# First experts of a four-layer block: every token through eight experts, or rows sorted by each token's two choices

## Chip, cores and metric

One core of a Trainium2 chip. The metric is the time on the device of one execution, in microseconds (us): the median of the runs. Five engines run side by side, each with its own queue: TensorE (PE, with PEld for its weight loads), VectorE (DVE), ScalarE (ACT), GpSimd (POOL) and SyncE (SP, which issues plain DMAs). They meet at semaphores.

## The reference

Images are embedded into 64 x 37 = 2368 tokens of 256 numbers, pass a state-space layer, a first expert layer (two of eight experts for each token, and a shared one), attention, and a second expert layer (one of eight). All float32. The part that matters:

```python
scores = sigmoid(x @ gate_weight.T);  sfc = scores + gate_bias
# the better group of four experts, in it the two best: topk_idx
topk_w = 2.5 * w / (w.sum(-1) + 1e-20)          # w: the two scores
cw = zeros((T, 8)).at[arange(T)[:, None], topk_idx].add(topk_w)
h = einsum('th,eih->tei', x, up_weights)         # 8 experts, 128 hidden each
r2 = maximum(h, 0) ** 2
routed = einsum('tei,ehi,te->th', r2, down_weights, cw)
sh = maximum(x @ shared_up.T, 0)                 # 512 hidden
return routed + sh * sh @ shared_down.T          # added to the residual h
```

`x` is the layer norm of the residual `h`, and attention reads the layer norm of the sum.

## The kernel before

Tokens lie in columns (hF: 2 halves x 128 partitions x 2368 columns), in eight chunks of 296 (CH) or nineteen tiles of 128 (TT, the last of 64). The whole kernel runs in one go; each stage is written out for every engine, and the order of an engine's instructions is the order in the file.

The stage in question begins when the state-space layer's output is added to h (pe_down, lines 1296 to 1319). Its layer norm and the gate's logits follow, three chunks deep; the logits are turned into rows (line 508) and copied (2134). DVE chooses the two experts and weighs them (2136 to 2160). PE meanwhile runs the shared expert for two chunks (pe_shared, 568). Then the weights are turned back (515), written to DRAM and read as a broadcast over partitions by SP (sp_gates, 698), so that every expert has a gate per column.

pe_moe (592), act_moe (632) and dve_moe (652) run the rest: for each chunk eight experts, and from the third chunk also the four pieces of the shared one. A piece is an up product into one of three PSUM banks (pe_up, 555), relu on ACT (643), gate and square on DVE (677, 683), and a down product that adds into the chunk's bank (619). At a chunk's end DVE adds the bank to h (692). The layer norm for attention of chunk c-1 lies between the pieces of chunk c: mean (402 or 405), centring (443), square (427), fold of the halves (458), variance (416), logarithm and exponential (434, 437), scaling (464).

The second expert layer, at the end, already works on sorted rows. POOL scatters each token's row of 514 words to a slot of its expert in DRAM (1083); SP reads tiles of 128 slots (982); PE turns a tile (1541), multiplies it with its expert's weights (1559, 1570); ACT and DVE copy that expert's weights to a fixed place, with the expert's number read into a register (1870, 2401); the results go out by an indirect DMA (1091). Its scatter's first part works on tokens 0 to 1663 while attention still ends.

SP's queue in between: up0, dn0 and w1 are loaded when the state-space layer ends (959 to 963), w2 once its gated output is done (965), then the gates. POOL's queue is empty from 418 us to attention's spreading of keys (1071).

Of the kernel before, what the change touches and what calls it, by code (L numbers as in the profile page):

```python
# [12 lines left out]
P = 128  # L13
NI, L = 64, 37
NP = L - 1
T = NI * L
IC = 8
CH = IC * L
NCH = NI // IC
# [26 lines left out]
EF = 2  # L46
# [16 lines left out]
NOBODY = 1 << 30  # L63

# [42 lines left out]
def build(nc, small, dense, patches, w_lin, a_rows, up0, dn0, w1, w2, b1, b2, gates_dram, slots,  # L107
          rows_dram, delta_dram, late_rows, late_delta, h_dram, gate_dram, out):
    with ExitStack() as ctx:
# [137 lines left out]

        a_off[0] = 0
# [60 lines left out]
        HALVED = {"scan": 0, "attn": NCH, "moe1": 2 * NCH}  # L309
# [23 lines left out]
        MOE = {}  # L333
        for ph in ("moe0",):
            MOE[ph] = {n: sem(f"{ph}_{n}") for n in
                       ("logits", "logits_copied", "logits_turned", "shared_up", "shared_relu",
                        "shared_hid", "route", "routeT", "cwT_first", "cwT", "gates_first", "gates_out", "gates_in0", "gates_in1",
                        "up", "relu", "hid", "down", "h", "gate1", "lg", "exp")}
# [48 lines left out]
        def rows_scattered(n, end):  # L387

            return 16 * len([t for t in range(end) if t % NR // 2 == n and t != EARLY])
# [6 lines left out]
        def pe_mean(pe, s, c, bank, deep=1):  # L396
            h = hF0 if s == "scan" else hF
            if s in HALVED:
                pe.wait_ge(LN["halved"], 2 * (HALVED[s] + c) + 1)
            pe.wait_ge(LN["centered"], LN_FROM[s] + c + 3 - deep)  # L400
            if s in HALVED:
                nc.tensor.matmul(ps[:, bank, 0:CH], ones[:], hsum, start=True, stop=True).then_inc(LN["mean"], 1)
                return
            for k in range(HALVES):
                mm = nc.tensor.matmul(ps[:, bank, 0:CH], ones[:], h[:, k, ds(c * CH, CH)],
                                      start=(k == 0), stop=(k == HALVES - 1))
            mm.then_inc(LN["mean"], 1)

        def pe_var(pe, s, c, j, bank, deep=1):
            if s in HALVED:  # L410
                pe.wait_ge(LN["halved"], 2 * (HALVED[s] + c) + 2)
            else:
                pe.wait_ge(LN["squared"], LN_FROM[s] + c + 1)
# [99 lines left out]
        WB = [0, 5, 6, 7, 0]  # L513

        def pe_turn_weights(pe, s, n_route, weights):

            pe.wait_ge(s["route"], n_route)
            for t in range(TT):
                if t == 16:
                    pe.wait_ge(s["cwT_first"], 1)  # L520
                mm = nc.tensor.transpose(ps[0:E8, WB[t // 4], (t % 4) * P:(t % 4 + 1) * P],
                                         weights[:, t, :], ident)
                if t % 4 == 3 or t == TT - 1:
                    mm.then_inc(s["routeT"], 1)

        def copy_weights(eng, copy, s, b, done):

            n = min(512, TP - b * 512)
            eng.wait_ge(s["routeT"], b + 1)
            copy(cwT[:, b * 512:b * 512 + n], ps[0:E8, WB[b], 0:n]).then_inc(done, 1)  # L530

# [12 lines left out]

        def piece(c, j, nt):

            if isinstance(c, int) and c < 2:
                return c * E8 + j, (c * E8 + j) % 3
            skipped = 2 * (nt - E8)
            return c * nt + (j - skipped), (j - skipped) % 3  # L550

        def pieces(c, nt):
            return E8 if isinstance(c, int) and c < 2 else nt
# [14 lines left out]
        def pe_shared(pe, s, up_w, dn_w, begun=0):  # L568

            for g in range(2 * 4 + 2):  # L570
                if begun <= g < 8:
                    pe_shared_up(pe, s, up_w, g)
                if g >= 2:
                    g -= 2
                    pe.wait_ge(s["shared_hid"], g + 1)
                    for m in range(HALVES):
                        nc.tensor.matmul(ps[:, 1 + 2 * (g // 4) + m, 0:CH],
                                         dn_w[:, E8 + g % 4, m * P:(m + 1) * P], hid2[:, g % 3, :],
                                         start=(g % 4 == 0), stop=False, skip_group_check=True)

        def act_shared(act, s):
            for g in range(8):
                act.wait_ge(s["shared_up"], g + 1)
                nc.scalar.activation(hid[:, g % 3, :], ps[:, 5 + g % 3, 0:CH],
                                     ACT.Relu).then_inc(s["shared_relu"], 1)
                act.wait_ge(s["shared_relu"], g + 1)

                nc.scalar.activation(hid2[:, g % 3, :], hid[:, g % 3, :],
                                     ACT.Square).then_inc(s["shared_hid"], 1)


        def pe_moe(pe, s, ln, nt, up_w, dn_w):
            pe.wait_ge(s["cwT"], 4)
            pe.wait_ge(s["cwT_first"], 1)

            def norm_mean(c):
                pe.wait_ge(LN["logvar"], LN_FROM[ln] + c + 2)
                pe_mean(pe, ln, c, 0)

            def step(c, cj, on):  # L600
                if not on(0):
                    return
                n = pieces(c, nt)
                for j in range(n + 2):
                    if on(1) and j == 5:
                        norm_mean(c - 1)
                    if on(1) and j == 9:
                        pe_var(pe, ln, c - 1, 1 - cj, 0)
                    if j < n:
                        g, b = piece(c, j, nt)  # L610
                        pe.wait_ge(s["relu"], g + 1)
                        pe_up(up_w, j * P, ds(c * CH, CH), 5 + b).then_inc(s["up"], 1)
                    if j == 0:
                        pe.wait_ge(s["h"], c + 1)
                    if j >= 2:
                        g, b = piece(c, j - 2, nt)
                        pe.wait_ge(s["hid"], g + 4)
                        for m in range(HALVES):
                            mm = nc.tensor.matmul(ps[:, 1 + 2 * cj + m, 0:CH],  # L619
                                                  dn_w[:, j - 2, m * P:(m + 1) * P], hid2[:, b, :],  # L620
                                                  start=(j == 2 and n == nt), stop=(j == n + 1),
                                                  skip_group_check=True)
                mm.then_inc(s["down"], 1)

            staged(pe, step, 1)
            return norm_mean

        def act_exp(act, ready, done, sign):
            act.wait_ge(ready, 1)
            nc.scalar.activation(sc[:], lg[:], ACT.Exp, scale=sign).then_inc(done, 1)  # L630

        def act_moe(act, s, ln, nt):
            act.sem_inc(s["relu"], 3)

            def step(c, cj, on):
                if not on(0):
                    return
                n = pieces(c, nt)
                for j in range(n):
                    g, b = piece(c, j, nt)  # L640
                    act.wait_ge(s["up"], g + 1)
                    act.wait_ge(s["hid"], g + 1)
                    nc.scalar.activation(hid[:, b, :], ps[:, 5 + b, 0:CH],  # L643
                                         ACT.Relu).then_inc(s["relu"], 1)
                    if on(1) and j == 6:
                        act_square(act, ln, c - 1, 1 - cj)
                if on(1):
                    act_rstd(act, ln, c - 1, 1 - cj, 0)

            staged(act, step, 1)  # L650

        def dve_moe(dve, s, ln, nt):
            dve.sem_inc(s["hid"], 3)
            dve.sem_inc(s["h"], 2)

            def step(c, cj, on):
                if not on(0):
                    dve_center(dve, ln, c - 1, 0)
                    dve_fold(dve, ln, c - 1, 1 - cj)
                    dve_scale(dve, ln, c - 1, 1 - cj)  # L660
                    return
                gates_in = s["gates_in0" if cj == 0 else "gates_in1"]
                start = isinstance(c, int) and c == 0
                if start:
                    dve.wait_ge(s["gates_first"], 16)
                else:
                    dve.wait_ge(gates_in, (c - cj) * 8 + 16)
                for j in range(pieces(c, nt)):
                    if start and j == EF:
                        dve.wait_ge(gates_in, 16)  # L670
                    g, b = piece(c, j, nt)


# [1883 lines left out]
```

## Time and profile before

| | us |
|---|---|
| median of 3 runs (1020.41 to 1030.2) | 1030.07 |
| the profiled execution | 1023.47 |
| its span, first to last instruction | 1021.7 |

| engine | busy us | share of the span |
|---|---|---|
| PE | 884.9 | 87% |
| DVE | 688.1 | 67% |
| ACT | 504.9 | 49% |
| POOL | 288.9 | 28% |

The profile is one execution, with every instruction's start and length. Busy shares are means over stages that differ; which wait ends last has to be read stage by stage. In the trace's chain of waits one follows the end back from what released it. The granted clock of PE has two levels, 2.4 GHz (shown as 1.00) and 1.2 GHz (0.50); a stretch shows their mean.

### The profile page before, as it was taken

The numbers are of one execution on the slowest core, as the hardware profiler recorded it, in microseconds if no ns is written. First come the engines' busy times: TensorE is split into PE (matmuls) and PEld (weight loads), VectorE is DVE, ScalarE is ACT, GpSimd is POOL, SyncE is SP. The second block draws the span as 40 slices with busy tenths as digits, with TensorE's granted clock in tenths as the row PEclk, the third lists the DMA queues.
The fourth block names the chain that finished last, engine by engine and source line by source line (L and its number), as shares of the span: only waits on it lengthen the run. The fifth ranks groups of instructions, "written<-read, shape, count | busy, mean of one in ns | idle before, by whom it ended". The sixth has DMA issues, their size and how long they took to land.

```text
span 1021.7 us, 17736 instructions
## 1 busy us (share of the span) xinstructions
PE 884.9 (87%) x6041; PEld 592.8 (58%) x6041; DVE 688.1 (67%) x1190; ACT 504.9 (49%) x954; POOL 288.9 (28%) x357
## 2 busy tenths in 40 slices
PE   7997587778878876799899999989999999759996
PEld 5773444333334332346677777747666666449996
DVE  3553888898989999754455544437777778555553
ACT  1226677888889885243222222234444444334442
POOL 4942803333233322000000000034445542242222
PEclk9997759998899999999999999978999999779998
DMA  6382678654212213850411111000000000163331
GB/s 255 105 279 119 212 247 257 165 158 111 53 36 60 57 38 113 356 237 11 139 56 48 47 47 47 0 1 2 1 2 1 0 1 2 62 212 95 93 104 35
DMA packets 96407, 98.67 MB, mean 97 GB/s; under 512 B 64462, under 2 KB 81743, under 8 KB 94800
## 3 DMA queue, kind: packets, MB, share of 16 engines
q1 hardware_dynamic: 93600, 90.44, 28.2%
q0 software_dynamic: 2736, 7.30, 1.9%
q8 instruction: 42, 0.69, 0.3%
q14 instruction: 29, 0.24, 0.1%
HBM read 71.04 MB, written 39.18 MB: 108 GB/s over the span
## 4 chain that ended last, share of the span: by engine, by line
PE 58%; DVE 19%; issue 11%; ACT 8%; DMA 3%; SPq 0%; ACTq 0%; DVEq 0%; POOL 0%; POOLq 0%
PE ps L557 9%; PE ps L619 9%; DVE mem L2084 6%; PE ps L1559 5%; PE ps L1115 4%; PE ps L1570 4%; PE ps L1445 3%; PE ps L1379 3%; PE ps L1233 3%; DVE mem L2068 2%; ACT mem L1680 2%; PE ps L1401 2%; PE ps L1141 1%; PE ps L416 1%; PE ps L1193 1%
## 5 line engine op out<-in xcount | busy, mean ns | idle before, releaser
L1071 POOL TENSOR_TENSOR mem<-mem 128x296 f32<-128x296 f32 x128 | 88.1, 723 | 346.0 <-ACT mem L1776 312.5
L1680 ACT ACTIVATE mem<-ps 128x512 f32<-128x512 f32 x288 | 155.1, 615 | 24.9 <-PE ps L1193 17.8
L1048 POOL TENSOR_SCALAR mem<-mem,sm 128x16 f32<-128x16 f32 x148 | 98.6, 687 | 185.4 <-PE ps L1233 185.4
L1193 PEld LDWEIGHTS ps<-mem 64*128 64x128 bf16 x1140 | 63.0, 100 | 86.5 <-ACT mem L1680 67.1
L557 PE MATMUL ps<-mem 128*128 (+1 forms) x384 | 110.1, 416 | 0.6 <-DVE mem L530 0.6
L1200 PE MATMUL ps<-mem 64*128 64x512 bf16 x296 | 67.3, 416 | 48.3 <-DVE ps L2073 22.2
L643 ACT ACTIVATE mem<-ps 128x296 f32<-128x296 f32 x88 | 36.7, 418 | 135.0 <-PE ps L557 130.7
L619 PE MATMUL ps<-mem 128*128 128x296 f32 x352 | 99.9, 413 | 2.5 <-DVE mem L683 2.5
L1193 PE MATMUL ps<-mem 64*128 64x128 bf16 x1140 | 93.5, 232 | 6.9 <-ACT mem L1680 6.7
L2068 DVE TENSOR_TENSOR mem<-mem 128x1024 f32<-128x1024 f32 x72 | 88.1, 1224 | 15.0 <-ACT mem L1680 15.0
L2073 DVE TENSOR_TENSOR ps<-mem 128x1024 f32<-128x1024 f32 x72 | 88.5, 1229 | 8.0 <-ACT mem L1705 7.8
L1233 PE MATMUL ps<-mem 128*32 128x512 f32 x592 | 86.4, 656 | 7.8 <-issue 3.4
L1705 ACT ACTIVATE mem<-ps 128x1024 f32<-128x1024 f32 x74 | 75.7, 1023 | 28.2 <-PE ps L1200 27.5
L2084 DVE TENSOR_TENSOR mem<-mem,ps 128x1024 f32<-128x1024 f32 x72 | 87.3, 1212 | 1.0 <-PE ps L1200 1.0
L557 PEld LDWEIGHTS ps<-mem 128*128 128x128 f32 x384 | 73.1, 191 | 25.1 <-issue 2.1
L619 PEld LDWEIGHTS ps<-mem 128*128 128x128 f32 x352 | 66.5, 190 | 24.1 <-DVE mem L683 3.8
L683 DVE TENSOR_TENSOR mem<-mem 128x296 f32<-128x296 f32 x88 | 41.1, 467 | 36.5 <-ACT mem L643 34.3
L1200 PEld LDWEIGHTS ps<-mem 64*128 64x128 bf16 x296 | 17.6, 95 | 75.0 <-DVE ps L2073 39.5
L677 DVE TENSOR_TENSOR mem<-mem 128x296 f32<-128x296 f32 x64 | 29.9, 466 | 45.2 <-ACT mem L643 39.4
L1115 PE MATMUL ps<-mem 128*128 128x288 f32 x192 | 50.8, 418 | 5.2 <-DMA mem<-in_patches 5.2
L1559 PEld LDWEIGHTS ps<-mem 128*128 128x128 f32 x416 | 52.0, 197 | 3.0 <-issue 1.8
L1559 PE MATMUL ps<-mem 128*128 128x128 f32 x416 | 52.5, 281 | 1.1 <-ACT mem L1865 1.1
(260 smaller groups left out, 1572.3 us busy)
## 6 DMA issues: line engine op xcount, KB each, us to landing
mem<-gates SPq DMA_DIRECT2D x7, 1184.0 KB, 6.0
mem<-in_w SPq DMA_DIRECT2D x2, 4096.0 KB, 16.2
slots<-mem SPq DMA_DIRECT2D x1, 6682.0 KB, 23.8
mem<-slots SPq DMA_DIRECT2D x26, 257.0 KB, 2.7
mem<-in_patches SPq DMA_DIRECT2D x7, 864.0 KB, 4.4
mem<-factor_rows SPq DMA_DIRECT2D x296, 16.0 KB, 1.8
mem<-factor_rows SPq DMA_DIRECT2D x37, 128.0 KB, 2.3
mem<-delta_rows SPq DMA_DIRECT2D x9, 512.0 KB, 4.8
```

Source lines behind the costliest of these rows:

```text
L557: mm = nc.tensor.matmul(ps[:, bank, 0:CH], w[:, k, row0:row0 + P], xn[:, k, cols], start=(k == 0), stop=(k == HALVES - 1))
L619: mm = nc.tensor.matmul(ps[:, 1 + 2 * cj + m, 0:CH], dn_w[:, j - 2, m * P:(m + 1) * P], hid2[:, b, :], start=(j == 2 and n == nt), stop=(j ...
L1048: nc.gpsimd.tensor_scalar(c_win4[:, t % WINS * 2 + r, :, w0:w0 + 8].rearrange("p j (x i) -> p j x i", i=2)[:, :, :, i], c_all[:, r * 16:r ...
L1071: last = nc.gpsimd.tensor_tensor(kbd[p % 2][:, a, im, :, :], bc(kT[cj][:, a, t0:t0 + L], 1, 8), bc(mask, 2, L), ALU.mult)
L1115: mm = nc.tensor.matmul(ps[:, 2 * j + m, 0:IC * NP], wl[:, f, m * P:(m + 1) * P], xin[:, j, f, :], start=(f == 0), stop=(f == FK - 1))
L1193: mm = nc.tensor.matmul(ps[:, ring_bank(at_), e * BT:(e + 1) * BT], a_stat[64 * r:64 * r + 64, g, e, :], delta_in[b % 2][64 * r:64 * r + 6 ...
L1233: mm = nc.tensor.matmul(ps[32 * j:32 * j + 32, Y_BANK, :], c_win[:, win:win + 32], state(t, quad // 2)[:, quad % 2 * 512:quad % 2 * 512 + ...
L1559: mm = nc.tensor.matmul(ps[:, 2 + j, f * P:(f + 1) * P], w1c[j][:, k, f * P:(f + 1) * P], slot_xT[j][:, k, :], start=(k == 0), stop=(k == 1))
L1680: nc.scalar.activation(decay_slots[b % 2][:, :, 4 * k:4 * k + 4], ps[:, ring_bank(at_), :].rearrange("p (e t) -> p t e", e=4), ACT.Exp).th ...
L2068: nc.vector.tensor_tensor(state(t, m), decay_of(t, m), state(t - 1, m), ALU.mult).then_inc(multed, 1)
L2073: nc.vector.tensor_tensor(ps[:, GROW_BANK:GROW_BANK + 2, :].rearrange("p b n -> p (b n)"), decay_of(t, m), state(t - 1, m), ALU.mult).then ...
L2084: nc.vector.tensor_tensor(now, now, ps[:, INJ_BANK:INJ_BANK + 2, :], ALU.add).then_inc(added, 1)
```

## The change

The eight experts no longer run over all columns. Each token gets two slots, one in a list for its first choice and one for its second; both lists are sorted by expert, each expert's part filled up to whole tiles of 128, so that each list has ST = 26 tiles.

- DVE keeps the two one-hot choices apart (picks); PE counts them with two products of 304 columns as soon as the choice stands; fourteen dependent DVE steps turn the counts into slot numbers (index0), and further ones into the expert of each tile (expert0) and the two gates.
- Before that PE turns the normalised rows (38 transposes), ACT copies them (ten copies), and POOL scatters them to `slots` with 38 indirect DMAs, 19 to each list.
- PE runs the shared expert for six chunks meanwhile (24 units), the last two (8 units) later.
- 26 pairs of tiles follow, 13 of each list: SP reads a pair when a buffer comes free (up to four ahead), PE turns it, ACT and DVE copy the two experts' weights, then up, relu, square, down, copy, and SP writes the pair to `y_dram`.
- POOL gathers the first list's results for all tokens (19 indirect DMAs) and, after the last pair is written, the second's (19, eight buffers). ACT scales the first by its gate, DVE adds the second times its gate, PE turns the tile back, DVE adds it to h.
- The layer norm before attention runs chunk by chunk between these tiles, its mean by two products on h instead of a sum on DVE and one product.
- w2 of the second expert layer loads when the stage ends, since its place holds the rows until then. All semaphore counts of the second layer shift by the pairs before it.

The diff, cut to its core:

```diff
-            sp.wait_ge(y_gated, NCH)
+            def read_pair(k):
+                if k == 0 or k == LIST0:
+                    sp.wait_ge(sent[k // LIST0], 16 * TT)
+                if k >= RB:
+                    sp.wait_ge(x_turned, k - RB + 1)
+                sp.dma_start(x_pair[k % RB], slots[...]).then_inc(slots_in[k % RB], 16)
+            def write_pair(k):
+                sp.wait_ge(y_ready, k + 1)
+                sp.dma_start(y_dram[k // LIST0][...], y_pair[k % 2]).then_inc(y_kept[k % 2], 16)
+            for k in range(RB):
+                read_pair(k)
+            for k in range(PAIRS0 + 2):
+                if k + RB < PAIRS0:
+                    read_pair(k + RB)
+                if k >= 2:
+                    write_pair(k - 2)
+            sp.wait_ge(MOE["moe0"]["h"], TT)
             sp.dma_start(w2s, w2).then_inc(ffn1_in, 16)
-            sp_gates(sp, MOE["moe0"])
...
+            pool.wait_ge(s["routed"], 2)
+            for l in range(2):
+                for t in range(TT):
+                    pool.wait_ge(rows_copied, t // 2 + 1)
+                    nc.gpsimd.indirect_dma_start(out=halves, ..., in_=rows_all[0:n, t, :]).then_inc(sent[l], 16)
...
+            for t in range(TT):
+                nc.gpsimd.indirect_dma_start(out=y1_rows[0:n, t, :], ..., in_=y_dram[0], ...)
+            pool.wait_ge(x_turned, PAIRS0)
+            for j in range(2):
+                pool.wait_ge(y_kept[j], 16 * len(range(j, PAIRS0, 2)))
+            for t in range(TT):
+                if t >= 2 * RB:
+                    pool.wait_ge(s["combined_turned"], t - 2 * RB + 1)
+                nc.gpsimd.indirect_dma_start(out=y2_row[t % (2 * RB)][0:n, :], ..., in_=y_dram[1], ...)
...
-            pe_shared(pe, MOE["moe0"], up0s, dn0s, begun=3)
-            pe_turn_weights(pe, MOE["moe0"], 1, rt1)
-            last_mean = pe_moe(pe, MOE["moe0"], "attn", 12, up0s, dn0s)
+            for n in range(2, SHARED0 + 2):
+                if 3 <= n < SHARED0:
+                    pe_shared_up(pe, s, up0s, n)
+                pe_shared_down(pe, s, dn0s, n - 2)
+                for g in rows_turned_at(n):          # n = 2: groups 0 to 4, n = 3: 5 to 9
+                    turn_rows0(g)
+                if n == 3:                           # then the two counting products
...
+            turn_pair(0)
+            for k in range(PAIRS0):
+                up_of(k)
+                if k + 1 < PAIRS0:
+                    turn_pair(k + 1)
+                if k >= 1:
+                    down_of(k - 1)
+            down_of(PAIRS0 - 1)
...
+            for n in range(REST0 // 2 + TT):         # REST0 = 8
+                if n < REST0:
+                    pe_shared_up(pe, s, up0s, SHARED0 + n)
+                if 2 <= n < REST0 + 2:
+                    pe_shared_down(pe, s, dn0s, SHARED0 + n - 2)
+                u = n - REST0 // 2
+                if -1 <= u < TT - 1:
+                    turn_combined(u + 1)
+                for c in range(NCH - 1):
+                    if u == LAST_TILE[c] + 1:        # LAST_TILE = 2 4 6 9 11 13 16 18
+                        norm_mean(c)
+                    if u == LAST_TILE[c] + 2:
+                        pe_var(pe, "attn", c, c % 2, 0)
...
-            act_moe(act, MOE["moe0"], "attn", 12)
+            copy_up(0)                               # two weight copies, each behind a register load
+            for k in range(PAIRS0):
+                if k >= 1:
+                    relu_pair(k - 1)
+                copy_pair(k)
+                if k + 1 < PAIRS0:
+                    copy_up(k + 1)
+            relu_pair(PAIRS0 - 1)
...
-            dve_moe(dve, s, "attn", 12)
+            for k in range(PAIRS0):
+                copy_down(k)                         # two weight copies, each behind a register load
+                square_hidden(k)
+                if k >= 1:
+                    copy_y(k - 1)
+            copy_y(PAIRS0 - 1)
+            for n in range(REST0 // 2 + TT):
+                u = n - REST0 // 2
+                if -1 <= u < TT - 1:
+                    combine(u + 1)
...
+                if u >= 0:
+                    add_routed(u)
+                for c in range(NCH):
+                    if u == LAST_TILE[c] + 2:
+                        dve_fold(dve, ln, c, c % 2)
+                    if u == LAST_TILE[c] + 1:
+                        dve_center(dve, ln, c, 0)
+                    if u == LAST_TILE[c] + 3:
+                        dve_scale(dve, ln, c, c % 2)
```

## Rows read from the trace of the kernel before

**Rows 1.** The page's first part: busy us, share of the span, instructions.

```profile
PE 884.9 (87%) x6041; PEld 592.8 (58%) x6041; DVE 688.1 (67%) x1190; ACT 504.9 (49%) x954; POOL 288.9 (28%) x357
```

**Rows 2.** Busy time by stretches, first and second expert stage; columns as in line two.

```profile
core 0: us, PE busy (x) PEld busy (x) DVE busy (x) ACT busy (x) POOL busy (x), PEclk, DMA share, GB/s
500.00:650.00 150.00, 150.00 (x602) 113.68 (x602) 76.06 (x155) 38.86 (x90) 0.00 (x0) 1.00 0.15 49
925.00:1000.00 75.00, 75.00 (x523) 70.61 (x522) 42.72 (x100) 32.96 (x62) 19.67 (x20) 1.00 0.35 101
```

**Rows 3.** The chain of waits, 460 to 500 us: start, length, what.

```profile
475.58 1.00 PE ps L557 x4
...
486.23 4.71 DMA mem<-gates
```

**Rows 4.** The timeline at the stage's end: start, length, engine, line, operation.

```profile
672.25 0.77 DVE L692 TENSOR_TENSOR mem<-mem,ps 128x592 f32 x1 [0.93 <-PE ps L619]
...
673.73 0.74 PE L402 MATMUL ps<-mem,ones 128*128 128x296 f32 x2 [0.66 <-issue]
...
674.50 0.77 DVE L443 TENSOR_TENSOR mem<-mem,ps 128x592 f32<-128x592 f32 x1 [0.88 <-PE ps L402]
...
675.31 0.70 ACT L427 ACTIVATE mem<-mem 128x592 f32<-128x592 f32 x1 [0.27 <-DVE mem L443]
...
676.56 0.77 PE L416 MATMUL ps<-mem,ones 128*128 128x296 f32 x2 [0.90 <-DVE mem L458]
...
677.36 0.51 ACT L434 ACTIVATE mem<-ps,sm 128x296 f32<-128x296 f32 x1 [0.81 <-PE ps L416]
...
679.75 1.32 POOL L1071 TENSOR_TENSOR mem<-mem 128x296 f32<-128x296 f32 x2 [261.49 <-ACT mem L1776]
```

**Rows 5.** DVE: the logits' copy in the timeline, groups by size (mean ns).

```profile
467.13 0.32 DVE L2134 COPY mem<-ps 128x152 f32<-128x152 f32 x1 [4.26 <-PE ps L508]
...
L2424 DVE TENSOR_TENSOR mem<-ps,mem 128x256 f32<-128x256 f32 x26 | 11.0, 425 | 21.3 <-PE ps L1570 21.3
...
L2358 DVE TENSOR_TENSOR mem<-mem 128x624 f32<-128x624 f32 x1 | 0.8, 808 | 0.0
...
L2154 DVE TENSOR_TENSOR mem<-mem 128x152 f32<-128x152 f32 x1 | 0.3, 318 | 0.0
```

**Rows 6.** A tile of the second experts: PE's loads, register load, copies (ns min/median/max).

```profile
945.62 0.25 PEld L1541 LDWEIGHTS ps<-sm,mem 128*128 128x128 f32 x2
...
945.84 1.60 PEld L1570 LDWEIGHTS ps<-mem 128*128 128x128 f32 x8
...
947.47 1.97 PEld L1559 LDWEIGHTS ps<-mem 128*128 128x128 f32 x16
...
L1870 ACTq TENSOR_LOAD <-expert_i x26: 273/278/523, 906.3 to 1003.0; - x26
...
L2407 DVE COPY mem<-mem x26: 416/582/652, 908.2 to 1002.9; 128x512 f32 x26
...
L1835 ACT ACTIVATE mem<-ps 128x512 f32<-128x512 f32 x18 | 10.3, 595 | 7.3 <-PE ps L1503 6.8 <-DMA slots<-mem,slot_i 0.5
...
L1865 ACT ACTIVATE mem<-ps 128x256 f32<-128x256 f32 x26 | 10.0, 384 | 50.9 <-PE ps L1541 50.9
```

**Rows 7.** POOL's timeline, two of the 19 scatters of the second experts.

```profile
887.95 0.96 POOL L1083 DMA_INDIRECT slots<-mem,slot_i  x1 [0.30 <-issue]
...
904.28 1.27 POOL L1083 DMA_INDIRECT slots<-mem,slot_i  x1 [0.30 <-ACT mem L1835]
```

**Rows 8.** DMAs, us from issue to landing: scatters of line 1083, then issues by size.

```profile
DMA to landing us min/median/max: 3.0/3.6/6.6
...
mem<-slots SPq DMA_DIRECT2D x26, 257.0 KB, 2.7
...
factor_rows<-mem SPq DMA_DIRECT2D x2, 256.0 KB, 4.2
...
out_h<-mem,slot_token POOLq DMA_INDIRECT x26, 2.4
```

**Rows 9.** Busy time by stretches as in Rows 2: attention's start, second experts' start.

```profile
673.00:679.00 6.00, 4.31 (x13) 1.93 (x12) 2.34 (x5) 4.11 (x8) 0.00 (x0) 0.92 0.01 1
679.00:690.00 11.00, 8.89 (x25) 3.98 (x26) 3.16 (x7) 3.07 (x5) 10.25 (x16) 0.50 0.00 0
...
912.00:918.00 6.00, 4.87 (x22) 4.21 (x23) 1.00 (x2) 1.04 (x3) 0.93 (x2) 0.59 0.65 254
```

More of the change, by code:

```diff
@@ L63 @@
 NOBODY = 1 << 30
+HROW = ROW // 2
+PAIRS0 = ST
+LIST0 = PAIRS0 // 2
+SHARED0 = 24
+REST0 = 4 * NCH - SHARED0
+LAST_TILE = [-(-(c + 1) * CH // P) - 1 for c in range(NCH)]
+MOVED0 = [16 * len(range(n, TT, NR // 2)) for n in range(NR // 2)]
+READ0 = [16 * len(range(n, PAIRS0, RB)) for n in range(RB)]
+ROWS0 = -(-TT // 2)
 F32, BF16, I32 = mybir.dt.float32, mybir.dt.bfloat16, mybir.dt.int32
@@ L331, in build @@
         down_ps, scan_h = sem("down_ps"), sem("scan_h")
[L333 to L338, printed above, removed]
+        MOE = {"moe0": {n: sem(f"moe0_{n}") for n in
+                        ("logits", "logits_copied", "logits_turned", "shared_up", "shared_relu", "shared_hid",
+                         "shared_down", "shared_h", "lg", "exp", "routed", "counted", "sums_taken",
+                         "y1_in", "y1_scaled", "combined", "combined_turned", "h")}}
+        sent = [sem("moe0_sent0"), sem("moe0_sent1")]
+        y_kept = [sem("moe0_y_kept0"), sem("moe0_y_kept1")]
         MOE["moe1"] = {n: sem(f"moe1_{n}") for n in ("logits", "logits_copied", "logits_turned")}
@@ L387, in rows_scattered @@
         def rows_scattered(n, end):
-            return 16 * len([t for t in range(end) if t % NR // 2 == n and t != EARLY])
+            return MOVED0[n] + 16 * len([t for t in range(end) if t % NR // 2 == n and t != EARLY])
         block = ctx.enter_context(nc.Block())
@@ L581, in act_shared @@
[L581 to L650, printed above, removed]
@@ new lines, in pe_shared_down @@
+        def pe_shared_down(pe, s, dn_w, g):
+            pe.wait_ge(s["shared_hid"], g + 1)
+            if g == 4:
+                pe.wait_ge(s["sums_taken"], 1)
+            if g % 4 == 0 and g >= 8:
+                pe.wait_ge(s["shared_h"], g // 4 - (1 if g < SHARED0 else 0))
+            for m in range(HALVES):
+                mm = nc.tensor.matmul(ps[:, shared_bank(g) + m, 0:CH],
+                                      dn_w[:, E8 + g % 4, m * P:(m + 1) * P], hid2[:, g % 3, :],
+                                      start=(g % 4 == 0), stop=(g % 4 == 3))
+            if g % 4 == 3:
+                mm.then_inc(s["shared_down"], 1)
@@ new lines, in _ @@
+            for n in range(2, SHARED0 + 2):
[5 more added lines that the diff above has]
+                if n == 3:
+                    pe.wait_ge(rows_copied, ROWS0)
+                    pe.wait_ge(s["routed"], 1)
+                    pe.wait_ge(late_in, 16)
+                    both = picks.rearrange("p l t e -> p (l t e)")
+                    nc.tensor.matmul(ps[:, 0, 0:2 * TT * E8], S("before"), both, start=True, stop=True)
+                    nc.tensor.matmul(ps[:, 4, 0:2 * TT * E8], ones[:], both, start=True,
+                                     stop=True).then_inc(s["counted"], 1)
@@ new lines, in up_of @@
+            def up_of(k):
+                j = k % 2
+                pe.wait_ge(w1_top, k + 1)
+                pe.wait_ge(x_copied, k + 1)
+                if k >= 2:
+                    pe.wait_ge(hid_biased, k - 1)
+                for i in range(2):
+                    for h in range(HALVES):
+                        mm = nc.tensor.matmul(ps[:, 4 + j, i * P:(i + 1) * P], up_pair[j][:, i, h, :],
+                                              xT_pair[j][:, i, h, :], start=(h == 0), stop=(h == HALVES - 1))
+                mm.then_inc(hid_ps, 1)
@@ new lines, in down_of @@
+            def down_of(k):
+                j = k % 2
+                pe.wait_ge(w1_low, k + 1)
+                pe.wait_ge(hid_relu, k + 1)
+                if k >= 2:
+                    pe.wait_ge(y_ready, k - 1)
+                for i in range(2):
+                    mm = nc.tensor.matmul(ps[:, 6 + j, i * D:(i + 1) * D], r2_pair[j][:, i, :], dn_pair[j][:, i, :],
+                                          start=True, stop=True)
+                mm.then_inc(y_ps, 1)
+            pe.wait_ge(s["routed"], 2)
@@ new lines, in _, with copy_up @@
+            for n in range(SHARED0):
+                act_shared(act, s, n)
+                for g in rows_turned_at(n):
+                    copy_rows0(g)
+            def copy_up(k):
+                for i in range(2):
+                    tile0 = 2 * k + i
+                    e = act.value_load(expert0[0:1, tile0 // ST, tile0 % ST:tile0 % ST + 1], min_val=0,
+                                       max_val=E8 - 1)
+                    if k >= 2 and i == 0:
+                        act.wait_ge(hid_ps, k - 1)
+                    last = nc.scalar.activation(up_pair[k % 2][:, i, :, :], up0s[:, :, ds(e * P, P)], ACT.Copy)
+                last.then_inc(w1_top, 1)
@@ new lines, in _, with copy_down @@
+            for c in range(SHARED0 // 4):
+                add_shared(c)
+            def copy_down(k):
+                for i in range(2):
+                    tile0 = 2 * k + i
+                    e = dve.value_load(expert0[0:1, tile0 // ST, tile0 % ST:tile0 % ST + 1], min_val=0,
+                                       max_val=E8 - 1)
+                    if k >= 2 and i == 0:
+                        dve.wait_ge(y_ps, k - 1)
+                    last = nc.vector.tensor_copy(dn_pair[k % 2][:, i, :],
+                                                 dn0s[:, ds(e, 1), :].rearrange("p o d -> p (o d)"))
+                last.then_inc(w1_low, 1)
```

436 lines of the change are left out of this document (292 added, 144 removed).

## The prediction

> **What bounds the kernel now.** I read the page's busy shares first: TensorE (PE) is busy 87% of the span, no other engine over 67% [rows 1]. An average says nothing of a stage, so the table by stretches came next. In the first expert stage (500 to 650 us) PE has no gap at the full granted clock, while the DMA share is 0.15 [rows 2]. The chain of waits says what fills it: groups of four product instructions, 1.00 us each [rows 3]. One product of 296 columns is two instructions, so 0.50 us. The stage runs 8 experts x 8 chunks x 4 products = 256 routed products (128 us) and 128 shared ones (64 us) for every token, though a token uses two experts. Last I read the handover in the timeline: the last addition to h ends at 672.25 + 0.77 = 673.0, the last chunk's normalisation follows, and GpSimd (POOL) opens attention at 679.75 [rows 4]. So the stage is PE work; each product removed counts until another engine, a transfer or a latency ends last. The latencies are hidden now: chunk c-1 is normalised beneath chunk c's products.
>
> **What changes, step by step.** Times are us of the profiled span. Everything up to the copy of the turned logits at 467.13 stays [rows 5]. The sum removes 256 routed products and the gate loads on SP (4.7 on the chain at 486.23 [rows 3]), and builds a new stage in five steps.
>
> *1. Lists.* Logits are copied at 467.5 [rows 5]. ScalarE then does the exponential, eight instructions of the first four shared units (about 0.4 each, by the 128x256 row) and ten row copies at 0.60 [rows 6]: 9.6, and I give 2.2 for handovers with PE, which turns the 38 half-rows beside it at 0.11 each (two begin 0.22 before the next group [rows 6]). Counting follows at 479.3 and takes 1.2 (four instructions of 304 columns, like the group of 1.00). VectorE (DVE) then has 14 dependent steps to the slot numbers. The trace has 152 elements at 0.32 and 624 at 0.81 [rows 5], so 304 cost about 0.48; nine such, one scan of some 0.8 and four small ones make 6.2. Numbers stand at 486.7; bounds 485 (every step like 152 elements) and 490 (like 624).
>
> *2. Scatters beneath the shared expert.* POOL issues one scatter per 0.96 + 0.30 = 1.26 [rows 7]. The 19 of the first list end at 511, land 3.6 later [rows 8], and a pair of tiles read in 2.7 [rows 8] plus issue is there at 518. PE meanwhile has 42 half-units (20 ups, 22 downs, each two products, 1.00) from 480.5 to 522.5, and DVE's last addition ends at 523.4. So lists and scatters cost nothing: PE covers them with some 5 us to spare; if numbers came 10 us late, 5 would show. The second list's 19 end at 535 + 3.6, and are wanted only at pair 13 (about 554).
>
> *3. Pairs.* 26 pairs, always 52 tiles whatever the choices. From the loads of the last stage [rows 6], PE needs 0.44 for 4 turns, 0.99 for 8 up instructions, 0.82 for 4 down instructions: 2.25. ScalarE has relu 0.38, the copy of turned rows 0.60, two weight copies of some 0.38 and two register loads (0.28 each [rows 6], about 0.5 with the register steps behind them): 2.2 to 2.7. DVE has two weight copies, a square, a copy of 512 and two loads: about 2.2. Lower bound 2.2 (PE alone). The loop up, relu, copy, up is 0.9 + 0.4 + 0.6 plus handovers, 2.1, so it fits; nothing excludes that the loads stand in series with it, which gives 3.0. The nearest row is the last expert stage, where the same three engines keep PE without a gap [rows 2], so I take 2.3. Transfers per pair are 512 KB; that stage moves 101 GB/s at a share of 0.35, so full share moves some 290, 1.8 us a pair: under 2.3, not far. First up at 524.7, 25 x 2.3 = 57.5, the last pair's way out 3.8: the last result is copied at 586.0.
>
> *4. Gathers.* The first list's 19 gathers start when 13 pairs are written (about 560) and end at 584, beneath the pairs. The second list waits for the last write. SP's queue holds reads and writes in one order; a read is issued four pairs ahead, so a write waiting there delays none. 256 KB written takes 2.7 to 4.2 [rows 8]; I take 3.2: 589.2. A gather is shown nowhere; by scatters 2.4 to 3.6 [rows 8], so the first tile stands at 592.5. The gathers queue ahead of attention's first POOL work, which needs the finished h anyway.
>
> *5. Tail.* PE has eight shared units left, 14 half-units before the first mean, five turns of 0.22 and 1.2 of waiting for that tile: mean(0) starts at 602.3. From here the normalisation has no cover. Mean to logarithm is 673.73 to 677.87 = 4.1 now [rows 4]; the mean by two products adds 0.5, so 4.7 with handovers. PE's order (turn, mean, turn, var) and the wait of a mean on the last logarithm make chunks serial. PE is then 40% busy. The stretch 679 to 690, 81% busy, shows a granted clock of 0.50, the 1.2 GHz level, after PE had idled for 1.7 of 6 us from 673 to 679 [rows 9]; at that level mean and var cost 1.5 more, 6.2 a chunk. I take 4.7 for two chunks and 6.2 for four, plus 0.8 for the two chunks of three tiles: mean(6) starts near 637, its centring and the last addition end near 640. POOL's 1.26 a tile and DVE's 1.5 (2 x 0.43 a tile [rows 5], 2 us of normalisation per 2.3 tiles) lie under 6.2 per 2.3 tiles. After it the last variance, compress and mean come in line instead of beneath products: 1.5 more at 2.4 GHz, 5.7 at 1.2; I take 4.
>
> The second expert's 4 MB of w2 now load after this stage; they land in time for 913 and cost nothing.
>
> **The sum.** Before: 673.0. After: 640 + 4. So 29 off the profiled execution of 1023.5 (span 1021.7 and 1.8 around it): 994.5. That execution lies 6.6 below the median of the three runs shown (1020 to 1030), so the same 29 off the median is 1001; I say **998**. PE's own work falls by about 65 (128 less 59 of pairs, less 4 of turns); over half is given back in step 5.
>
> **A rule against it.** DVE's copies and POOL's issues meet in step 4. The row at 904.28 shows an issue of 1.27 instead of 0.96 while DVE works [rows 7], and DVE's copies of 512 take 0.42 to 0.65 [rows 6]: a meeting costs 0.1 to 0.3, and the gathers' 5 us of cover takes that. The Trainium skill (SBUF — State Buffer, "SBUF: two separate sides") says that POOL cannot write its DMA descriptors while a float32 SBUF copy holds the port pair that DVE and GpSimd share, and it measured 620 ns becoming about 3100. By an estimate from that figure 19 gathers would take 59 us, and the run would gain little or nothing. The scatter rows do not bear that out.
>
> **Rivals.**
> - *The clock stays up in the tail.* All six chunk periods at 4.7, and 1.5 instead of 4 behind: 9 less, **989**. For it: shared units lie between the first tiles, and a chunk period of 4.7 leaves no long pause. Against: 679 to 690 stayed low at a higher busy share.
> - *Pairs are bound by ScalarE's loads and hops.* 3.0 a pair instead of 2.3: 18 more, **1016**. For it: the register load stands between two copies. Against: the last stage hides one such load on three engines.
> - *Gathers wait for DVE's copies* (the other side; the rule above as a mechanism of this kernel). If a gather issues only between two pairs' rounds, its pace is 2.3 + 1.26 = 3.56: the first 19 end at 628 instead of 584, 38 after the last write, and the second 19 outlast the tail's chain by some 22: **1058**. At a pace of 1.5 the cover is used, at 2.7 the gain is gone, from 3.1 it is over 1% slower.
> - *PE stays at 1.2 GHz through all pairs* because each has gaps: 26 x 2.25 = 59 more less the slack, **1052**. The first tile after 8 us of idling ran at that level (0.59 in 912 to 918 [rows 9]), then rose and stayed, so a dense pair loop should raise itself. If for half the pairs: no change.
>
> That the work isn't cut is no rival: the tiles are fixed in the code.
>
> **Chances.** The forecast 0.50 (988 to 1008: pairs 2.2 to 2.6, clock mixed); clock up 0.15, and 0.03 for still better; slow pairs 0.17; gathers 0.10; low clock in the pairs 0.05. A measurement here can tell about 1% from no change. Faster by over 1% (under 1019.8): 0.50 + 0.15 + 0.03 + half of the slow pairs = 0.77. Within 1%: the other half and the mild half of the last two, 0.12. Slower: 0.11. The range 980 to 1026 leaves out slow gathers and the low clock.
>
> **What would show it.** Slot numbers at about 487 and scatters 1.26 apart; PE without a gap to 522; pairs 2.3 apart at granted clock 1.00; the first gathers finished before the last write; the first tile of the second list near 592; chunk means 4.7 to 6.2 apart at a clock under 0.7; the last addition to h near 640. Pairs over 2.6, gathers over 1.5 apart, or a chain of waits with DMA in the pairs would make it wrong.

## The result, and the profile after

| | median us | range, runs | against the kernel before |
|---|---|---|---|
| before | 1028.99 | 1020.22 to 1034.52, 16 | |
| changed | 1034.61 | 1029.85 to 1039.12, 16 | 1.006 [1.0036, 1.0084] |

The forecast was 998, with a range of 980 to 1026. The changed kernel is no faster, and by the interval slightly slower. Its profiled execution took 1032.82 (span 1031.0), 38.3 over the 994.5 that the sum gave for the profiled one. First the page's busy line of the changed kernel, beside [rows 1]:

```profile
PE 847.7 (82%) x6022; PEld 563.7 (55%) x6022; DVE 678.1 (66%) x1192; ACT 547.2 (53%) x1044; POOL 358.1 (35%) x440
```

PE is busy 37 us less, where 65 were forecast, and idle for 46 more. The table by stretches, to be read beside [rows 2] and [rows 9], says where (columns as in its first line):

```profile
core 0: us, PE busy (x) PEld busy (x) DVE busy (x) ACT busy (x) POOL busy (x), PEclk, DMA share, GB/s
500.00:650.00 150.00, 122.63 (x627) 92.69 (x626) 64.33 (x148) 73.82 (x168) 64.59 (x68) 0.89 0.50 150
540.00:550.00 10.00, 10.00 (x70) 8.60 (x70) 7.03 (x19) 7.32 (x18) 0.00 (x0) 1.00 0.87 248
640.00:650.00 10.00, 4.87 (x11) 2.45 (x12) 3.41 (x9) 2.45 (x5) 1.18 (x1) 0.50 0.03 7
650.00:660.00 10.00, 5.34 (x13) 2.92 (x14) 4.10 (x9) 2.45 (x5) 0.00 (x0) 0.50 0.00 0
925.00:1000.00 75.00, 74.90 (x521) 70.54 (x521) 42.78 (x101) 32.88 (x61) 19.05 (x20) 1.00 0.34 96
```

The pairs (540 to 550) keep PE full at the high clock. The tail (640 to 660) has no engine busy over 54%, hardly any DMA, and the granted clock at 0.50: there a chain of latencies sets the time. The marks of the steps in the timeline of the changed kernel (start, length, engine, line, operation, idle time before and its releaser):

```profile
489.29 1.19 POOL L1001 DMA_INDIRECT slots<-mem  x1 [38.32 <-DVE mem L2331]
...
526.11 1.13 PE L1340 MATMUL ps<-mem 128*128 128x128 f32 x8 [0.78 <-ACT mem L1855]
...
541.69 1.03 PE L1352 MATMUL ps<-mem 128*128 128x256 f32 x4
...
543.99 1.03 PE L1352 MATMUL ps<-mem 128*128 128x256 f32 x4
...
546.29 1.03 PE L1352 MATMUL ps<-mem 128*128 128x256 f32 x4
...
588.73 0.69 DVE L2383 COPY mem<-ps 128x512 f32<-128x512 f32 x1 [0.65 <-DMA routed_rows<-mem]
...
589.86 0.69 DVE L2383 COPY mem<-ps 128x512 f32<-128x512 f32 x1 [0.44 <-DMA routed_rows<-mem]
...
593.46 0.96 POOL L1023 DMA_INDIRECT mem<-routed_rows,mem  x1 [6.75 <-DMA routed_rows<-mem]
...
613.47 1.16 PE L448 MATMUL ps<-mem,ones 128*128 128x296 f32 x4
...
670.38 2.34 PE L448 MATMUL ps<-mem,ones 128*128 128x296 f32 x4
```

In order: first scatter, first up product, three pairs 2.30 apart, the last two results copied, the first gather of the second list, mean(0), mean(6); mean(c) is the product for the mean of chunk c. The miss of 38.3 adds up from such marks:

| stretch | forecast | measured | miss |
|---|---|---|---|
| to the last result | 586.0 | 589.9 | 3.9 |
| last result to mean(0) | 16.3 | 23.6 | 7.3 |
| mean(0) to mean(6) | 34.7 | 56.9 | 22.2 |
| mean(6) to attention on POOL (684.79) | 13.8 | 14.4 | 0.6 |
| attention to the last scatter's start | 335.6 | 335.2 | -0.4 |
| last scatter's start to the end | 6.3 | 11.0 | 4.7 |

So 29.5 of it lies in the tail, and 4.7 behind the start of POOL's last scatter. Now one chunk of the tail, from one mean to the next:

```profile
640.95 2.18 PE L448 MATMUL ps<-mem,ones 128*128 128x296 f32 x4
...
643.17 0.77 DVE L486 TENSOR_TENSOR mem<-mem,ps 128x592 f32<-128x592 f32 x1 [2.42 <-PE ps L448]
643.98 0.70 ACT L470 ACTIVATE mem<-mem 128x592 f32<-128x592 f32 x1 [5.16 <-DVE mem L486]
644.58 0.49 ACT L1879 ACTIVATE mem<-mem 128x256 f32<-128x256 f32 x1
645.17 0.48 DVE L2398 SCALAR_TENSOR_TENSOR mem<-mem 128x256 f32<-128x256 f32 x1 [1.23 <-ACT mem L1879]
...
645.71 0.69 PE L1374 MATMUL ps<-sm,mem 128*128 128x128 f32 x2 [2.58 <-DVE mem L2398]
645.90 0.46 DVE L501 TENSOR_TENSOR mem<-mem 128x296 f32<-128x296 f32 x1
...
646.42 1.35 PE L459 MATMUL ps<-mem,ones 128*128 128x296 f32 x2
647.81 0.51 ACT L477 ACTIVATE mem<-ps,sm 128x296 f32<-128x296 f32 x1 [2.74 <-PE ps L459]
648.35 0.45 ACT L480 ACTIVATE mem<-mem 128x296 f32<-128x296 f32 x1
648.71 0.49 ACT L1879 ACTIVATE mem<-mem 128x256 f32<-128x256 f32 x1
649.30 0.48 DVE L2398 SCALAR_TENSOR_TENSOR mem<-mem 128x256 f32<-128x256 f32 x1 [2.94 <-ACT mem L1879]
...
649.84 0.69 PE L1374 MATMUL ps<-sm,mem 128*128 128x128 f32 x2 [2.06 <-DVE mem L2398]
...
650.32 2.18 PE L448 MATMUL ps<-mem,ones 128*128 128x296 f32 x4
```

L1879 is ScalarE's scaling of a first-list tile by its gate, one tile an iteration. It has nothing to wait for (the last of its rows was issued at 585.8 and landed within 4.9), but it stands in ScalarE's queue behind the square (L470), which waits for the centring, and in the next iteration behind logarithm and exponential (L477, L480), which wait for the variance. The tile's sum on DVE (L2398) waits for it, the turn on PE (L1374) for the sum, and PE's queue holds the next variance or mean behind that turn. DVE's waits from 600 to 674 us (releaser, us in total, times, longest) show how often it ends DVE's idling:

```profile
DVE mem L2398 <- ACT mem L1879: 31.9, 15, 2.9
DVE mem L486 <- PE ps L448: 11.3, 6, 2.5
```

### The profile page after: what moved, and what is told of

It is laid out like the page before. It is cut to its first block, busy times and chain, and to the rows that moved or that the text cites. A ratio compares the mean times of both kernels' runs of the same rounds, so it can differ in the third digit from the quotient of the medians.

```text
span 1031.0 us, 18097 instructions
## 1 busy us (share of the span) xinstructions
PE 847.7 (82%) x6022; PEld 563.7 (55%) x6022; DVE 678.1 (66%) x1192; ACT 547.2 (53%) x1044; POOL 358.1 (35%) x440
## 4 chain that ended last, share of the span: by engine, by line
PE 51%; DVE 21%; issue 13%; ACT 8%; DMA 3%; POOL 1%; SPq 0%; DVEq 0%; ACTq 0%; POOLq 0%
DVE mem L2226 6%; PE ps L1632 5%; PE ps L1083 5%; PE ps L1643 4%; PE ps L1518 3%; PE ps L1451 3%; PE ps L571 3%; DVE mem L2210 3%; PE ps L594 2%; PE ps L1201 2%; PE ps L1340 2%; PE ps L459 2%; PE ps L1352 2%; PE ps L1109 2%; PE ps L1473 1%
## 5 line engine op out<-in xcount | busy, mean ns | idle before, releaser
L970 POOL TENSOR_SCALAR mem<-mem,sm 128x16 f32<-128x16 f32 x148 | 94.4, 660 | 189.6 <-PE ps L1201 189.6
L470 ACT ACTIVATE mem<-mem 128x592 f32<-128x592 f32 (+1 forms) x32 | 22.3, 696 | 86.1 <-DVE mem L486 86.0
L1001 POOL DMA_INDIRECT slots<-mem x38 | 36.6, 963 | 49.6 <-DVE mem L2331 38.3
L1632 PEld LDWEIGHTS ps<-mem 128*128 128x128 f32 x416 | 52.0, 197 | 3.1 <-issue 1.9
L1059 POOL DMA_INDIRECT out_h<-mem,slot_token x26 | 25.6, 984 | 77.7 <-DVE mem L2699 74.4
L507 DVE TENSOR_TENSOR mem<-mem 128x592 f32<-128x592 f32 (+1 forms) x32 | 26.2, 820 | 36.4 <-ACT mem L480 36.4
L1643 PE MATMUL ps<-mem 128*128 x208 | 49.3, 380 | 0.1
L1518 PEld LDWEIGHTS ps<-mem 111*64 111x64 f32 (+1 forms) x768 | 36.6, 128 | 21.2 <-ACT mem L1940 20.4
L1518 PE MATMUL ps<-mem 111*64 111x51 f32 (+1 forms) x768 | 41.1, 221 | 8.4 <-ACT mem L1940 8.4
```

The source lines that it names most:

```text
L970: nc.gpsimd.tensor_scalar(c_win4[:, t % WINS * 2 + r, :, w0:w0 + 8].rearrange("p j (x i) -> p j x i", i=2)[:, :, :, i], c_all[:, r * 16:r ...
L1518: mm = nc.tensor.matmul(ps[64 * im:64 * im + nq, 5, ab * VB:(ab + 1) * VB], probT[0:KG * L, ab // KG, ab % KG, 64 * im:64 * im + nq], vm[p ...
L1632: mm = nc.tensor.matmul(ps[:, 2 + j, f * P:(f + 1) * P], w1c[j][:, k, f * P:(f + 1) * P], slot_xT[j][:, k, :], start=(k == 0), stop=(k == 1))
L1643: mm = nc.tensor.matmul(ps[:, 6 + j, 0:D], hid_r[j][:, k, :], w2s[:, ds(e * 4 + k, 1), :].rearrange("p o d -> p (o d)"), start=(k == 0), s ...
```

## The experiments

Theory S: the place of the scaling in ScalarE's queue makes the tail long. Rivals: C, PE's low clock and the normalisation's own chain; G, tiles that arrive late. The first four runs set these against each other.

**All rows scaled ahead.**

```diff
-                if n == 3:
+                if n == 0:
                     act.wait_ge(s["y1_in"], 16 * TT)
-                if 3 <= n < 3 + TT:
-                    scale_y1(n - 3)
+                for t in range(2 * n, min(2 * n + 2, TT)):
+                    scale_y1(t)
```

> ScalarE scales the first-list rows two tiles an iteration from the start of the tail, so no scaling stands behind a square or a logarithm. Theory S (ScalarE's queue: the scaling of a tile waits behind the square and the logarithm of a chunk, and the tile's sum, turn and the next mean wait for it): mean(0) goes from 613.5 to about 603, the chunk period from 9.5 to about 6.5, the last mean from 670.5 to about 642; the time falls by 22 to 30, to 1003 to 1010 in the profiled run. Theory C (TensorE at 1.2 GHz and the normalisation's own chain set the period): the period stays over 8.5 and the time falls by less than 8, 1025 or more. Theory G (tiles arrive late by the gathers): no change.

Measured: 1008.9, 0.983 [0.976, 0.991] of the kernel before, 26 under the changed kernel. Last result to mean(0) is 17.6 instead of 23.6, mean(0) to mean(6) 39.5 instead of 56.9. The profiled run took 1013.5, above the forecast; its last result came at 594.5, 4.6 later than in the changed kernel, and mean(0) (612.1) and the last mean (651.6) came some 9 later than forecast, half of it for that reason. Between two means of its timeline no scaling stands:

```profile
636.74 2.34 PE L448 MATMUL ps<-mem,ones 128*128 128x296 f32 x4 [0.17 <-ACT mem L477]
...
639.12 0.77 DVE L486 TENSOR_TENSOR mem<-mem,ps 128x592 f32<-128x592 f32 x1 [1.15 <-PE ps L448]
...
639.92 0.70 ACT L470 ACTIVATE mem<-mem 128x592 f32<-128x592 f32 x1 [2.76 <-DVE mem L486]
...
640.66 0.47 DVE L501 TENSOR_TENSOR mem<-mem 128x296 f32<-128x296 f32 x1
...
641.18 1.36 PE L459 MATMUL ps<-mem,ones 128*128 128x296 f32 x2
...
642.57 0.51 ACT L477 ACTIVATE mem<-ps,sm 128x296 f32<-128x296 f32 x1 [1.95 <-PE ps L459]
...
643.13 2.34 PE L448 MATMUL ps<-mem,ones 128*128 128x296 f32 x4 [0.17 <-ACT mem L477]
```

A period of 6.4 at the low clock, where the changed kernel has 9.4 (640.95 to 650.32). S holds; G falls, as the gathers were not touched. Run once more beside the second group it gave 1010.4, 0.982 [0.977, 0.987]:

> The scaling ahead once more, as the yardstick of the other three on this chip: 1005 to 1010.

**Fillers for the clock alone.**

```diff
+            def keep_warm(n):
+                if n >= REST0 + 2:
+                    nc.tensor.matmul(ps[:, 5, 0:CH], ones[:], hF[:, 0, 0:CH], start=True, stop=True)
```

It is called ahead of turn_combined, norm_mean and pe_var.

> The changed kernel with one more product of 296 columns, into a bank nobody reads, ahead of each turn, mean and variance once the shared units are done; nothing is left out. Theory C: the granted clock is 1.00 from about 640 on, the last four chunk periods fall from 9.9 to 7.5 or less, and the time falls by 8 to 12, to about 1022. Theory S: the clock may rise, but the two extra ways through ScalarE's queue stay and the fillers take part of what the clock gives: 1027 to 1035.

Measured: 1032.0, 1.005 [1.001, 1.008]. The clock rises from the 0.50 of 640 to 670 to 1.00, 0.83 and 0.66 in its three tens, not to 1.00 throughout as C had it, and little comes of it. The first ten:

```profile
640.00:650.00 10.00, 4.70 (x19) 2.76 (x18) 4.18 (x10) 3.54 (x7) 0.00 (x0) 1.00 0.00 0
```

Mean(0) to mean(6) takes 54.7. Mean(3) to mean(4), for the most part at the risen clock, takes 9.1 (637.27 to 646.35), where a chunk of two tiles took 9.4 at the low clock, and the sum still waits for the scaling:

```profile
DVE mem L2406 <- ACT mem L1887: 32.8, 16, 3.4
```

C falls as the main cause: where the clock is back, the wait stays.

**Both.**

> Both edits. Theory S: period of about 6.5 from the scaling ahead, and of 5 where the clock is at 1.00: 5 to 8 under the scaling ahead alone, 996 to 1004. Theory C: all of the gain is the filler's, the same as the filler alone within 3.

Measured: 1005.8, 0.982 [0.974, 0.990], 2 over the forecast's upper end. Mean(0) to mean(6) is 35.1, two-tile chunks mostly 5.1; the clock is 1.00 from 600 to 690. At that clock the six chunks take 2 to 4 less than with the scaling alone ahead (37.5 to 39.5 in four executions below and above); the medians' difference (3) is within their intervals.

**The mean by one product again.**

```diff
-        SUMMED = ("scan", "moe1",)
+        SUMMED = ("scan", "attn", "moe1",)
...
+                    if u == LAST_TILE[c]:
+                        dve_sum(dve, ln, c, s["h"], LAST_TILE[c] + 1)
```

> The mean by two products undone: DVE adds the two halves of a chunk (0.46 us) and TensorE does one product for the mean, as in the kernel before; all else as in the changed kernel. At a granted clock of 0.50 the mean falls from 2.18 to about 1.1, and a DVE step of 0.46 with its handover is added ahead of it: by both theories within 3 us of the changed kernel (1030 to 1036). More than 5 to either side would say that the mean's products count for more than their length on the chain.

Measured: 1030.1, 1.004 [0.999, 1.009]: 4.5 under the changed kernel, where at most 3 was forecast, with intervals that overlap. From variance to variance a two-tile chunk takes 8.4 instead of 9.4. At the low clock the second product costs 1.0 a chunk. Step 5 had 0.5 for it at the high clock and 1.5 more for mean and variance together at the low one; the changed kernel's rows show 1.6 more (mean 1.16 to 2.18, variance 0.77 to 1.35).

**One tile ahead.** The smallest edit by which S can be tried:

```diff
-                if 3 <= n < 3 + TT:
-                    scale_y1(n - 3)
+                if 2 <= n < 2 + TT:
+                    scale_y1(n - 2)
```

(and the wait for the gathers at n = 2 instead of 3.)

> The changed kernel with one thing else: ScalarE scales tile n-2 instead of n-3 in iteration n, one iteration ahead of its sum. Theory S in its narrow form (only the place in ScalarE's queue counts, one iteration is enough): the chunk period falls from 9.5 to about 6.6 as with all scaled ahead, the time is 1008 to 1013. If the wait behind the shared units' ScalarE work needs more lead: mean(0) stays 20 behind the first gather of the second list, only the chunks gain, 1014 to 1019. If the scaling's place does not matter (the gain of the scaling ahead came from elsewhere): 1030 or more.

Measured: 1004.4, 0.980 [0.973, 0.988], no worse than all rows ahead. Last result to mean(0) is 16.5, mean(0) to mean(6) 37.5. One iteration of lead is enough, in both parts of the tail. DVE's waits for the scaling from 595 to 650:

```profile
DVE mem L2398 <- ACT mem L1879: 2.1, 2, 1.4
```

**The end of the program.** Between the start of POOL's last scatter and the end of the span lie 6.3 us before (45 indirect transfers; the two texts below have 6.35) and 11.0 after (121).

```diff
+            pool.drain()                 # behind the gathers; and again behind the scatters of the last stage
```

> The scaling ahead, and two instructions more: POOL drains once behind its last gather (it then idles until h is finished) and once behind the 19 scatters of the last stage. From the start of POOL's last scatter to the end of the span lie 6.35 us in the kernel before (45 indirect transfers) and 10.96 in the changed kernel (121): 0.061 for each of 76. Theory D (the end of the program pays 0.061 for each indirect transfer since POOL was last drained): 26 are left, so about 5.2 instead of 11.0, and the time is 5.8 under the scaling ahead, about 1003. Rival (the end grows with something else, such as the program's length): 11.0 stays, 1009.

Measured, with the scaling ahead: 1002.5, 0.976 [0.970, 0.981]; the interval overlaps that of the scaling ahead alone (1010.4), so it is the end itself that shows the effect. The last scatter and the span's end, in the kernel before, in the changed kernel, and with the drains:

```profile
core 0 of [0], span 1021.7 us
...
1015.38 0.98 POOL L1091 DMA_INDIRECT out_h<-mem,slot_token  x1 [0.95 <-DVE mem L2429]
```

```profile
core 0 of [0], span 1031.0 us
...
1020.03 0.98 POOL L1059 DMA_INDIRECT out_h<-mem,slot_token  x1 [0.95 <-DVE mem L2699]
```

```profile
core 0 of [0], span 1000.7 us
...
996.01 0.98 POOL L1061 DMA_INDIRECT out_h<-mem,slot_token  x1 [0.95 <-DVE mem L2701]
```

4.7 instead of 11.0. Each of these traces ends on POOL with a drain that the kernel does not write out: 3.75 long in the kernel before, 8.40 in the changed one, 2.17 behind the two drains added. Those two took 7.42 and 9.41, where POOL idled. The same in the kernel before, one drain ahead of its last 26 scatters:

> The kernel before with one drain of POOL ahead of its 26 last scatters, nothing else. By 0.061 for each indirect transfer that is no longer left for the end (19): from the start of the last scatter to the end of the span 6.35 becomes about 5.2, the time is 1 to 2 lower. Rival (the drain itself delays the last stage): no change or slower.

Measured: 1024.9, 0.997 [0.993, 1.000]. In time that is not told apart from no change; the end is, 4.7 instead of 6.3:

```profile
core 0 of [0], span 1023.8 us
...
1019.08 0.98 POOL L1092 DMA_INDIRECT out_h<-mem,slot_token  x1 [0.95 <-DVE mem L2430]
```

**Shared units along the tail.** The scaling ahead, and chunk 7's four units moved (PE's part; ScalarE's and DVE's move with it):

```diff
-                if n < REST0:
+                if n < 4:
                     pe_shared_up(pe, s, up0s, SHARED0 + n)
...
                         norm_mean(c)
+                        if c < 4:
+                            pe_shared_up(pe, s, up0s, SHARED0 + 4 + c)
...
                         pe_var(pe, "attn", c, c % 2, 0)
+                        if c < 4:
+                            pe_shared_down(pe, s, dn0s, SHARED0 + 4 + c)
```

> The scaling ahead, and the last four shared units (chunk 7's) no longer stand ahead of the first mean but one behind each of the means and variances of chunks 0 to 3. Theory (TensorE's shared units hold the first mean back, and idle TensorE lets the clock fall): mean(0) comes about 7 earlier behind the last result than with the scaling ahead alone (17.6 there), the clock stays at 1.00 to chunk 4, periods of 5.1 for a chunk of two tiles; the time is 6 to 10 lower, 999 to 1003. Rival (the units on the chain delay each chunk by their own length, 2.0): four chunks give back 8, no change against 1009.

Measured: 1002.6, 0.975 [0.967, 0.983], an interval that overlaps that of the scaling ahead alone. Mean(0) comes 12.6 behind the last result instead of 17.6, the clock is 1.00 to 630, and mean(0) to mean(4) has two-tile chunks of 5.1: the units fit between mean and variance. Mean(0) came 5 earlier, not 7.

**All of it, and a bank for the variance.** The variance of chunks 0 to 6 goes to bank 7, norm_mean waits for no logarithm before chunk 7, and the last four shared units, which used bank 7 too, take turns in two banks instead of three.

> Scaling ahead, drains, spread units, and the variance of chunks 0 to 6 in a bank of its own, so that a mean no longer waits for the logarithm of the chunk ahead. If the means are chained by that logarithm, a chunk of two tiles takes about 4.4 instead of 5.1: 4 less over six chunks, and with 5.8 from the drains and 6 to 10 from the spread units 990 to 996. If DVE (tile sums, centring, folding, scaling: about 4.1 a chunk) or the tiles' own chain sets the period, nothing comes from the bank: 994 to 998.

Measured: 993.1, 0.969 [0.963, 0.975]. The first five means follow at 5.08, 5.07, 6.59 and 5.07, as without the bank (5.07, 5.08, 6.58, 5.07). In these chunks a shared unit's down product (L600) and a turn stand between the variance and the next mean, and the logarithm (L477) has ended when that mean (L448) starts, so the bank has nothing to give. The next chunk, at the same clock, has no shared unit. There the mean starts while the logarithm still runs, and the period is 4.68:

```profile
621.71 1.16 PE L600 MATMUL ps<-mem 128*128 128x296 f32 x4
621.91 0.51 ACT L477 ACTIVATE mem<-ps,sm 128x296 f32<-128x296 f32 x1 [0.57 <-PE ps L459]
...
622.93 1.16 PE L448 MATMUL ps<-mem,ones 128*128 128x296 f32 x4
...
627.59 0.51 ACT L477 ACTIVATE mem<-ps,sm 128x296 f32<-128x296 f32 x1 [1.35 <-PE ps L459]
627.61 1.16 PE L448 MATMUL ps<-mem,ones 128*128 128x296 f32 x4
```

So at the high clock the logarithm ahead does not set the period where a shared unit stands in the chunk; without one the wait for it would have held this mean back by half a microsecond (to 628.1).

**And the fillers on top.**

> The version with all four edits, and one product of 296 columns that nobody reads ahead of each turn, mean and variance once the last shared unit is done. Without it the granted clock was 0.65 in 630 to 640 and 0.68 in 650 to 660. If the clock still costs there: 1.00 to 660, the chunks of two tiles at 5.1 to the last, 4 to 7 less, 986 to 990. If the fillers take what the clock gives: 991 to 996.

Measured: 992.0, 0.967 [0.961, 0.973]. The clock is 1.00 from 610 to 650, but mean(0) to mean(6) takes 36.1 where the run without fillers had 33.7, and the times are not told apart. Both versions are some 35 us under the kernel before and 41 under the changed one.

## Why the prediction was wrong

*Steps 1 to 4 held.* The first scatter starts at 489.3 (numbers forecast at 486.7; the stage's inputs came 1.4 later already, 1.2 of it by 88 us). PE's shared products ran to 523.8 (522.5 forecast), so lists and scatters did cost nothing. Pairs are 2.30 apart at a granted clock of 1.00 in the three shown, 2.36 on average over all (2.3 forecast); a read landed after 3.9 and not 2.7, by the page's DMA issues, still hidden. The last result is 3.9 late: 1.4 from before the stage, 1.4 in the steps from pair to pair (58.9 instead of 57.5), and 1.1 behind the last up product, where DVE's copy waited for the write of two pairs earlier (0.65 and 0.44 in the timeline). The second list's first gather starts 3.6 behind the last result (3.2 forecast for the write).

*Step 5, the tail, failed.* It put the chunk at 4.7 or 6.2 because it followed PE's order (turn, mean, turn, var) and the mean's wait on the logarithm, and added up POOL and DVE per tile. It never listed ScalarE's queue: "ACT scales the first by its gate" was costed nowhere. At 0.49 a tile its length is small; its place is not. In each chunk one scaling stands behind the square and one behind the exponential, so each time ScalarE, DVE and PE pass the work round once more. From square to variance that adds 1.2 (2.44 instead of 1.26 with the scaling ahead), from logarithm to mean 2.0 (2.51 instead of 0.56), together the 3 by which the period fell from 9.4 to 6.4. In front of mean(0) it stands behind a shared unit's relu and square, which wait for PE's next up product, and makes an iteration 3.4 instead of 2.2. With the scaling one tile ahead the same stretches take 16.5 and 37.5, where step 5 had 16.3 and 34.7. So the rest of the step holds within 3 us, and the runs with all scaled ahead or one tile ahead show the cause. (DVE's 1.5 a tile in that step is 1.7 by its own terms, 0.86 and 2 us over 2.3 tiles; it still lies under the chunk's period.)

*The end of the program was no step.* 76 more indirect transfers lengthen it by 4.7; step 4 asked when they run, not what they leave behind.

*The clock was right in kind.* The tail ran at 0.50 from 630 on as step 5 supposed for four of six chunks, but it was the smaller part: 2 to 4 us of the six chunks, once the scaling was ahead.

*The rivals.* None of them was the cause. The clock did not stay up in the tail, pairs were not bound by ScalarE, and PE did not stay at 1.2 GHz in them. Gathers did not wait for DVE's copies: the line of the first list's gathers (ns, least, median, most) shows them alike from 563 to 586, while DVE copies weights beside them (564.99, 0.29 long, within the gather of 564.49 to 565.45):

```profile
L1011 POOL DMA_INDIRECT mem<-routed_rows,mem x19: 944/946/1041, 563.1 to 585.8; - x19
```

By the rows it is the copy that waits. Of the 19 copies in this stretch three take 0.32, 0.41 and 0.52 instead of 0.29 (575.26, 577.67, 582.56); each began 0.54 to 0.75 into a gather and ended 0.11 to 0.12 behind the gather's end. The other 16 took 0.29 to 0.30.

By the Trainium skill (SBUF — State Buffer, "SBUF: two separate sides") a float32 copy of DVE that holds the shared port pair keeps POOL from writing its descriptors; the trace does not agree for these gathers, which keep 0.946 and a pace of 1.26.

*What was right.* With the scaling moved by one iteration the changed kernel is about 2% faster than the kernel before (0.980 [0.973, 0.988]), as most of the chances had it. The time of the change as made came out within 1%, on which 0.12 stood; by the terms given there (0.085 and half of 0.15) that chance is 0.16.

## What to carry to other kernels

Where a loop is written out per engine, list every instruction of every queue in one iteration, the cheap ones too, and ask for each what stands ahead of it in its own queue: an instruction whose inputs have long been there still waits for its neighbour's. Let such work run an iteration ahead. Where a stage loses its cover, count handovers rather than busy time, and use leftover work of the big engine as the filler that keeps the chain covered and the clock up.

## What had not been expected of the hardware

The end of the program costs time for each indirect transfer that POOL has issued since it was last drained: 4.7 from the last scatter's start with 26 left, 6.3 with 45, 11.0 with 121, so 0.06 to 0.09 each. Whether it goes by the transfers, their rows or their bytes was not parted. A drain placed where POOL idles anyway takes it off the end.
